# Edge scatters: twenty in each change of layer, ten or eleven in every step

## What was changed

Before, 23 steps of layer 0 (t from 2) hold 11 scatters, the steps t from 0 of layers 1 and 2 hold 12 until all 850 are done, which is at t = 22 of layer 2, and the changes into layers 1 and 2 hold 14 each. After, the change into layer 0 holds 20 as well, in five lots of four between the five last sums of exponentials; the changes into layers 1 and 2 hold 20 each; all steps t from -1 hold 10 in layers 0 and 1 (five ahead of the attention's root and five behind it; all ten behind it at t = -1), and 11 in layer 2 until t = 23. The first two refills are issued ahead of the loads of queries in the first change.

```diff
-SCATTERS_DRAIN = 14
-SCATTERS_STEP = {0: (6, 5), 1: (6, 6), 2: (6, 6), 3: (4, 4)}
+
+SCATTERS_DRAIN = (4, 4, 4, 4, 4)
+SCATTERS_STEP = ((5, 5), (5, 5), (6, 5))
...
             plan, done = {}, 0
-            for l in range(LAYERS):
-                for t in range(-1, GROUPS):
-                    if t >= (2 if l == 0 else 0):
-                        plan[l, t] = SCATTERS_STEP[l]
-                plan[l, GROUPS] = (SCATTERS_DRAIN, 0) if l < LAYERS - 1 else (EDGES, 0)
+            for l in range(-1, LAYERS - 1):
+                for t in range(-1, GROUPS) if l >= 0 else ():
+                    before, after = SCATTERS_STEP[l]
+                    plan[l, t] = (before, after) if t >= 0 else (0, before + after)
+                plan[l, GROUPS] = SCATTERS_DRAIN
...
+            assert done == ECOL
             return out
...
             def step(l, t):
                 if 0 <= l and t + 3 < GROUPS:
                     load_queries(l, t + 3)
-                if l == 0 and t == -1:
-                    load_attr(0)
-                    load_attr(1)
...
             def drain(l):
+                if l == -1:
+                    load_attr(0)
+                    load_attr(1)
                 load_queries(l + 1, 0)
...
             def drain(l):
                 if l >= 0:
                     forward_root(l, LAST)
-                for g in range(BLOCK_FIRST[-2], GROUPS):
+                for g, span in zip(range(BLOCK_FIRST[-2], GROUPS), SCATTER[l, GROUPS]):
                     key_sum(l + 1, g)
-                for span in SCATTER.get((l, GROUPS), ()):
                     scatter(span)
```

## The computation

```python
xn = layernorm(x)
# graph part: sum of edge rows per source node, mean, then a two-layer MLP
sums = segment_sum(edge_attr, src, 6250)
gnn = relu(concat(xn, sums / max(counts, 1), u) @ W1 + b1) @ W2 + b2
# mixer: 4 layers on xn
for i in range(4):
    h = layernorm(y) * ln1_g[i] + ln1_b[i]
    q, k, v = softmax_per_head(h @ Wq[i]), softmax_over_nodes(h @ Wk[i]), h @ Wv[i]
    y = y + (q @ (k.T @ v)) @ Wo[i] + bo[i]           # linear attention, 8 heads
    h = layernorm(y) * ln2_g[i] + ln2_b[i]
    y = y + gelu(h @ mW1[i] + b1[i]) @ mW2[i] + b2[i]
x = x + gnn + y
x = x + expert_ffn(layernorm(x))                      # one of 32 experts per node
```

## Baseline

| what | value |
|---|---|
| time, median of 3 runs | 2999.09 us (2998.55 to 3007.86) |
| the profiled execution's own time, and its span | 3025.94 us, 3024.2 us |
| busy share of TensorE (PE) and GpSimd (POOL) | 89%, 57% |
| share of the chain that ended last: PE, POOL | 39%, 28% |
| `mmat` of layers 0, 1 and 3 written (the end of their changes) | 332.0, 860.63, 1946.2 us |
| PE busy and its granted clock from 380 to 820 us (layer 0) | 434.33 of 440 us, 1.00 |
| PE busy and its granted clock from 925 to 1360 us (layer 1) | 422.18 of 435 us, 1.00 |
| root to root of one step in layer 0 (11 scatters) | 386.39 to 405.40 us |
| last root of layer 0's steps, first root behind the scatter that waits in layer 1 | 832.26, 880.98 us |

### One profiled run, no edit

The page is one execution under the profiler, slowest core; times in us unless marked ns, Lnnn a source line. Parts: engine busy times, 40 slices in busy tenths (PEclk is TensorE's granted clock), DMA queues, the critical chain, the costliest instruction groups (busy, mean ns, idle before and its releaser), DMA issues.

```text
span 3024.2 us, 56331 instructions
## 1 busy us (share of the span) xinstructions
PE 2684.0 (89%) x18946; PEld 2464.8 (82%) x18946; DVE 2130.8 (70%) x4836; ACT 1517.7 (50%) x2951; POOL 1725.8 (57%) x1611
## 2 busy tenths in 40 slices
PE   4788999999988999998999999788888898995398
PEld 2666889999978899997889999788888887995265
DVE  8887667776765666776667666688888887895054
ACT  0333466656635566563565665344444444763164
POOL 0011188777768888887888886154544544223565
PEclk7998999999999999999999999899999998997698
DMA  3000323222232222224223221232233222210343
GB/s 121 24 28 24 91 52 66 68 61 62 52 101 66 63 67 64 63 54 109 64 60 67 65 64 43 63 106 85 84 85 84 84 80 59 62 39 26 85 121 85
DMA packets 255489, 207.88 MB, mean 69 GB/s; under 512 B 165433, under 2 KB 194314, under 8 KB 255205
## 3 DMA queue, kind: packets, MB, share of 16 engines
q1 hardware_dynamic: 197606, 162.55, 19.8%
q0 software_dynamic: 57600, 41.75, 7.0%
HBM read 136.93 MB, written 70.16 MB: 68 GB/s over the span
## 4 chain that ended last, share of the span: by engine, by line
PE 39%; POOL 28%; issue 13%; DVE 13%; DMA 3%; ACT 2%; DVEq 1%; SPq 0%; ACTq 0%; another core or an unknown queue 0%; POOLq 0%
PE bank L380 35%; POOL edges_sorted L726 22%; PE bank L1814 3%; POOL r L704 3%; POOL tokens_sorted L791 2%; DMA staging<-in_edge_attr 2%; DVE xh L1269 2%; DVE hidh_lo L1305 1%; PE bank L2267 1%; POOL ehl L743 1%; DVE oh L1499 1%; DVE bn L1260 1%; DVE staging L1178 1%; DVE kmask L1172 1%; DVE res L1277 1%
## 5 line engine op out<-in xcount | busy, mean ns | idle before, releaser
L726 POOL DMA_INDIRECT edges_sorted<-staging,pos_i x850 | 1063.4, 1251 | 252.6 <-issue 232.2
L832 ACT ACTIVATE hid<-bank,b1p 128x250 f32<-128x250 f32 x800 | 331.3, 465 | 400.3 <-PE bank L380 361.0
L1305 DVE TENSOR_TENSOR hidh_lo<-hid,hidh_hi 128x500 fp32r<-128x500 f32 x400 | 295.1, 738 | 278.1 <-ACT hidh_hi L838 191.6
L380 PE MATMUL bank<-h_hi,w_hi 128*128 128x250 f32 x1600 | 479.5, 300 | 10.7 <-DVE h_lo L1289 10.1
L380 PE MATMUL bank<-w_hi,hidh_hi 128*125 128x256 f32 x1600 | 467.9, 292 | 0.0
L380 PE MATMUL bank<-w_hi,hidh_lo 128*125 128x256 f32 x1600 | 450.9, 282 | 0.0
L380 PE MATMUL bank<-w_lo,hidh_hi 128*125 128x256 f32 x1600 | 449.7, 281 | 0.0
L380 PE MATMUL bank<-h_hi,w_lo 128*128 128x250 f32 x1600 | 448.0, 280 | 0.0
L380 PE MATMUL bank<-h_lo,w_hi 128*128 128x250 f32 x1600 | 445.0, 278 | 0.0
L380 PE MATMUL bank<-wqk,h 128*125 128x256 f32 x1600 | 379.9, 392 | 0.6 <-ACT mbc L883 0.6
L380 PEld LDWEIGHTS bank<-wqk,h 128*125 128x125 f32 x1600 | 305.9, 195 | 46.8 <-issue 1.2
(11 more groups left out here) (288 smaller groups left out, 5722.3 us busy)
## 6 DMA issues: line engine op xcount, KB each, us to landing
staging<-edges_sorted SPq DMA_DIRECT2D x103, 260.0 KB
staging<-in_edge_attr SPq DMA_DIRECT2D x50, 531.2 KB
queries<-qn SPq DMA_DIRECT2D x100, 250.0 KB
qin<-queries SPq DMA_DIRECT2D x100, 250.0 KB
edges_sorted<-staging,pos_i POOLq DMA_INDIRECT x850
rows_in<-edges_sorted SPq DMA_DIRECT2D x50, 260.0 KB
yin<-tokens_sorted SPq DMA_DIRECT2D x81, 127.0 KB
raw<-in_L_mix_W SPq DMA_DIRECT2D x8, 1024.0 KB, 5.5
```

The costliest lines, as they stand in the source:

```text
L380: return nc.tensor.matmul(o, left, right, start=start, stop=stop, skip_group_check=True)
L726: nc.gpsimd.indirect_dma_start(out=edges_sorted, out_offset=bass.IndirectOffsetOnAxis(ap=pos_i[:, i:i + 1], axis=0), in_=stage[:, slot, j, ...
L832: a = nc.scalar.activation(hid[c % 2][:, j, :], chunks(PH[c % 2])[:, j, :], ACT.Gelu, bias=b1p[:, 2 * c + j:2 * c + j + 1])
L1305: nc.vector.tensor_tensor(hidh[c % 2][1][:, :, :], hid[c % 2][:, :, :], f32(hidh[c % 2][0][:, :, :]), ALU.subtract).then_inc(f_lo, 1)
```

## Expected

GpSimd was taken to bound steps of 12 scatters and TensorE those below 11, near 18.6 us. Gains of 71 us against costs of 72 came to nearly nothing; with a slight lean to gain, 2995 us, range 2962 to 3024.

## Measured

The edit cost 1.6% of the run time.

The changed kernel takes 3049.57 us (median of four runs, 3045.84 to 3052.29) against 2999.27 us: 1.0161 times as long, with an interval of 1.0148 to 1.0174. That is 50 us slower; I had put 2995 us, and 3024 at the most.

A forecast was written before the change was run, and what follows sets the result against it.

The forecast's parts named there:

- That GpSimd sets the pace at twelve scatters a step and TensorE below, at 18.6 us: Steps of layers 0 to 2: 20.12 us with 12 scatters, set by GpSimd; below 11 TensorE stays near 18.6 us.
- a gain of 36 us for layer 1 and 28 us for layer 2: Layer 1: 24 steps gain 1.5 us each, 36 us; layer 2: 21 steps gain 1.35 us each, 28 us.
- The gain in layer 0: Steps of layer 0, from 11 scatters to 10: 0.2 to 0.4 us in 23 steps, 7 us gained.
- The cost of the change into layer 0: Last sum of exponentials behind 16 scatters and a refill, about 25 us; 15 scatters before a root, 7 more; 32 in all.
- The cost of the change into layer 1: Into layer 1, the root behind the refill gets nine scatters after it lands, in place of one: 12 us.
- The cost of the change into layer 2: Eighteenth column needs a refill issued only behind the change, 15 us; ten more scatters follow: some 28 us.
- That TensorE hides part of the late roots: At the changes, TensorE hides part of the roots' delay; no size given, the reason for leaning a little to the gain.
- the two sums: Whole kernel: 71 us gained in the steps of layers 0 to 2, 72 us lost in the changes, nearly nothing.
- The way to a slower kernel that I had named: First refill lands later, step stays at 19 us, gain shrinks: about 3022 us; slower by over 0.3% had chance 0.33.

## Afterwards

### Why the prediction was wrong

**The main cause.** GpSimd's queue is in order, and the change put scatters (the indirect DMAs that sort the edges) into it ahead of the few small instructions that start a layer: the sums of exponentials that close the softmax, and the first two roots (a root is the inverse square root of a layer norm; each group of nodes has two in a layer, one ahead of its attention and one ahead of the next layer's keys, and can't go on without them). A scatter takes 1.5 us there, 1.25 busy and some 0.3 between two, and the other engines soon run out of other work at a change of layer: TensorE stood idle for 11 to 14 us until each late second root had run. Taken out one at a time, the ten or eleven scatters of steps -1, the lead-in step of each layer, were worth 43 us, the twenty of the change into layer 0 31 us, and the refill of the staging buffer that was awaited inside the change into layer 2 17 us: 91 us together. Against it stand the thinner steps. Between the second root and the last of each layer the three layers together became 44 us shorter in the changed kernel; a kernel with eleven scatters in every step, and the changes as before, was 28 us faster than the kernel before. The costs less the 44 us are the loss: 45 us in the traces, 50 in the timed runs.

**That GpSimd sets the pace at twelve scatters a step and TensorE below, at 18.6 us: right in kind, mis-sized, and this is the first step that failed.** I took the 18.6 us from one interval between two roots at the end of layer 2 (1867.96 to 1886.57 us), and so counted a gain of 36 us for layer 1 and 28 us for layer 2. From the second root to the last, these layers became 23.0 and 13.9 us shorter. The root at 1867.96 us had no idle time ahead of it: it had been held up by the scatters before it, which shortens the interval behind it. A pace is read over many steps. In after, the seventeen roots ahead of the next layer's keys, from the ninth group to the last, show it; here, of layers 0 and 1, in the timeline of GpSimd:

```profile
548.14 0.72 POOL L706 TENSOR_TENSOR r<-ve,minus_half 125x2 f32<-125x2 f32 x1 [2.73 <-DVE ve L1266]
...
867.93 0.72 POOL L706 TENSOR_TENSOR r<-ve,minus_half 125x2 f32<-125x2 f32 x1 [1.82 <-DVE ve L1266]
...
1084.30 0.72 POOL L706 TENSOR_TENSOR r<-ve,minus_half 125x2 f32<-125x2 f32 x1 [1.54 <-DVE ve L1266]
...
1403.94 0.72 POOL L706 TENSOR_TENSOR r<-ve,minus_half 125x2 f32<-125x2 f32 x1 [1.81 <-DVE ve L1266]
```

That is 319.8 and 319.6 us for 16 steps, 20.0 us each, and 319.3 us in layer 2 with eleven scatters; with eleven in all steps of all layers it was 320.1 us in layer 1 (1038.88 to 1359.00). Ten or eleven makes no difference there: TensorE's own pace is 20.0 us. The kernel before took 326.7 us with twelve in layer 1, so twelve cost 0.4 us a step, not 1.5. Only the steps ahead of these, which have less work for TensorE (129 matmuls a step in the trace, against 144 later), gained much: 16 of layer 1's 23 us.

The bound could be read before the change. From the second root of layer 1 to its last, the views by windows of before and after show TensorE's busy time (stretch, its length, PE busy):

```profile
881.00:1380.00 499.00, 477.18 (x3408) 448.39 (x3408) 330.88 (x758) 291.29 (x532) 411.92 (x359) 1.00 0.29 66
...
928.00:1404.00 476.00, 474.02 (x3406) 450.81 (x3406) 331.90 (x758) 291.77 (x532) 345.65 (x308) 0.99 0.27 60
```

Before, TensorE was idle there for 22 of 499 us, so thinner steps had some 22 us to give and not 36; they gave 23. After, it is idle for 2 of 476 us.

**The gain in layer 0: 7 us forecast, 7.4 measured, and the agreement is luck.** I spread it evenly, 0.2 to 0.4 us in each of 23 steps. Read from attention root to attention root in the traces, 6.8 us of it lie in the seven steps behind the second root (132.9 to 126.1 us) and 2.1 in the next sixteen, and the end of the layer gives 1.5 back.

**The cost of the change into layer 0: 32 us forecast, 43 measured.** The mechanism, 16 scatters and a refill ahead of the last sum of exponentials, was right. The refill landed at 320.3 us, where I had put 319, with some luck: it was issued 3 us later than I had put it and took 2 us less. The first root slipped by 30 us (25 forecast). What was mis-sized most is the second root: for the 15 scatters between the two roots 7 us more were forecast and 13 measured.

**The cost of the change into layer 1: 12 us forecast, 11.3 measured.** As forecast, nine scatters in place of one stand ahead of the second root, behind a refill that lands at the same distance from the last root as before (46 to 47 us).

**The cost of the change into layer 2: 28 us forecast, 35.9 measured.** The refill that is issued only behind the change was foreseen (it is the change's nineteenth scatter that needs it, not the eighteenth): GpSimd waited 19.68 us for it, and the first root came 19.5 us later than in the kernel before; 15 was forecast. Between the first two roots stand 17 scatters in place of 6, and they cost 16.4 us, where the forecast left 13.

**That TensorE hides part of the late roots: wrong.** It was my reason to lean to a gain. TensorE's queue is in order too, and holds the transposes of group 1, which need the second root, ahead of the last matmuls of group 0 (at 393.09 and 393.84 us in layer 0), so it stood idle for 10.77, 13.53 and 11.96 us at the start of the three layers. With the steps -1 emptied nearly the whole delay went away: the second root came 11.6, 11.6 and 13.1 us behind the first, and the kernel gained 43 us. Nothing was hidden beyond the 11.6 us that the second root's own input takes.

So the two sums, 71 us gained and 72 lost, measured 44 and 90. The way to a slower kernel that I had named, a later refill and steps that stay at 19 us, about 3022 us, had half of it right: the refill was on time, the steps stayed at 20.0 us in the greater part of each layer, and the costs, which it left at 72 us, were 90.

### What to carry to other kernels

A cheap instruction in an in-order queue costs what stands ahead of it: filler work belongs behind the last small instruction that another engine waits for, and not into the stretch where that engine soon has nothing else to do, however idle the queue looks there. When filler is spread, look at the buffer that feeds it as well: here four scatters moved out of a change, one each into the four steps before it, released a refill ahead of that change and saved 17 us. A pace that bounds a gain is read over many steps and from intervals at whose start nobody was held up, and the idle time of the engine that is to take over bounds the gain as well.

### What the runs showed of the hardware

TensorE's granted clock fell in the stall ahead of group 1's transposes of layer 0 and stayed low for a little after it. From the view by windows of after (PE busy, PEld, DVE, ACT, POOL, granted clock, DMA share, GB/s), the work before the stall, the stall, and the first 4 and the next 15 us of work after it:

```profile
369.00:382.00 13.00, 12.74 (x103) 12.33 (x102) 7.55 (x13) 9.39 (x16) 10.56 (x9) 1.00 0.61 155
382.00:393.00 11.00, 0.32 (x3) 0.11 (x1) 1.02 (x3) 0.00 (x0) 8.94 (x10) 0.63 0.59 171
393.00:397.00 4.00, 3.91 (x19) 3.91 (x20) 1.53 (x4) 0.57 (x1) 3.39 (x3) 0.50 0.44 96
397.00:412.00 15.00, 15.00 (x109) 14.53 (x108) 7.57 (x20) 7.33 (x16) 12.40 (x12) 0.95 0.23 52
```

After 11 us almost without work it resumed at 0.50, the lower of its two levels (1.2 GHz), 19 matmuls in 4 us where 103 fill the 13 us before the stall. At that earlier rate 19 take 2.4 us, so this stall cost some 1.6 us more than its length, an estimate from these rows. With steps -1 emptied, and no such stall, the clock is 1.00 from 366 to 400 us.

The scatter row of the page of after shows a mean of 1248 ns on the engine, while the same page gives 3.4 us from issue to landing as the median. The Trainium skill, in "Perfetto Trace Analysis", section "DMA Instruction — SWDGE (GPSIMD)", says that the profile ends such an instruction when its last descriptor is generated, and not when the data has moved; the two numbers agree with that. What holds up a root here is the 1.25 us on the engine and the gap behind it.
